# Four small reorderings in a chain of eleven transformer stages

**Profile.** One profiled execution on the slowest core, in us unless ns is written; L12 is line 12 of the kernel. 1 busy time (PEld: TensorE's weight loads), 2 busy tenths in 40 slices (PEclk: granted clock), 3 DMA queues, 4 the chain that ended last, 5 costly groups with the idle time before them and its releaser, 6 DMA issues.

```text
span 107.4 us, 2377 instructions; the slowest of 8 cores (106.0 to 107.4 us)
## 1 busy us (share of the span) xinstructions
PE 96.0 (89%) x877; PEld 72.3 (67%) x882; DVE 55.1 (51%) x248; ACT 60.1 (56%) x188; POOL 24.0 (22%) x65
## 2 busy tenths in 40 slices
PE   6949999999999889989789999897998999999970
PEld 2437987688797448469568569456765677488970
DVE  6416864464053695279998525465731443204282
ACT  5613813288446492347769549572813496459650
POOL 7720202000244050200887720210002000212000
PEclk9999999999999999999999999999999999999998
DMA  3699999989100000000000000000000000000000
GB/s 73 138 209 325 348 316 323 379 290 336 80 3 3 6 0 0 0 0 0 0 0 9 3 0 0 0 0 6 0 0 0 6 0 3 0 0 0 6 0 24
DMA packets 1884, 7.75 MB, mean 72 GB/s; under 512 B 464, under 2 KB 1232, under 8 KB 1488
## 3 DMA queue, kind: packets, MB, share of 16 engines
q1 hardware_dynamic: 1728, 7.53, 22.6%
q10 hardware_dynamic: 144, 0.07, 0.2%
HBM read 7.53 MB, written 0.07 MB: 71 GB/s over the span
## 4 chain that ended last, share of the span: by engine, by line
PE 67%; ACT 10%; DVE 8%; DMA 5%; issue 5%; POOL 2%; SPq 1%; DVEq 0%; ACTq 0%
PE PS L893 7%; PE PS L1127 6%; DMA W<-in_w 5%; PE PS L1157 5%; PE PS L906 5%; PE PS L1106 4%; PE PS L1136 4%; PE PS L1166 3%; DVE MX L1634 3%; PE PS L889 3%; ACT square L594 3%; PE PS L1399 2%; PE PS L959 2%; PE PS L965 2%; PE PS L1152 2%
## 5 line engine op out<-in xcount | busy, mean ns | idle before, releaser
L457 POOL TENSOR_TENSOR rstd<-var_eps,minus_half 128x1 f32<-128x1 f32 x10 | 5.6, 556 | 49.3 <-ACT square L594 49.3
L1634 DVE TENSOR_REDUCE MX<-PS 128x4 f32<-128x512 f32 (+2 forms) x20 | 9.8, 545 | 5.4 <-PE PS L1106 4.3
L1569 DVE TENSOR_TENSOR ZT<-XT,PS 128x128 f32<-128x128 f32 x8 | 2.3, 288 | 17.9 <-PE PS L965 9.3
L889 PE MATMUL PS<-zero_b 128*128 128x512 bf16 x28 | 9.8, 448 | 1.5 <-POOL zero_b L446 0.9
L589 ACT ACT_TABLE_LOAD x8 | 10.3, 1283 | 0.1
L693 ACT ACTIVATE E<-PS,MX 128x128 f32<-128x128 f32 (+2 forms) x24 | 6.0, 341 | 7.5 <-DVE MX L1634 7.5
L1127 PE MATMUL PS<-FIRST,MX 128*128 128x128 f32 (+1 forms) x48 | 7.1, 278 | 0.6 <-DVE MX L1634 0.4
L1127 PEld LDWEIGHTS PS<-FIRST,MX 128*128 128x128 f32 (+1 forms) x48 | 5.2, 141 | 1.6 <-DVE MX L1634 1.6
L889 PEld LDWEIGHTS PS<-zero_b 128*128 128x128 bf16 x33 | 3.7, 121 | 3.9 <-issue 2.3
L1136 PE MATMUL PS<-FIRST,E 128*77 128x128 f32 (+1 forms) x34 | 5.6, 279 | 0.6 <-ACT E L693 0.2
L594 ACT ACTIVATE square<-PS 128x129 f32<-128x129 f32 x9 | 2.5, 279 | 6.4 <-PE PS L893 6.4
(11 more groups left out here) (314 smaller groups left out, 245.9 us busy)
## 6 DMA issues: line engine op xcount, KB each, us to landing
W<-in_w SPq DMA_DIRECT2D x1, 2052.5 KB, 22.9
W<-in_w SPq DMA_DIRECT2D x1, 1920.0 KB, 13.6
W<-in_w SPq DMA_DIRECT2D x1, 1600.0 KB, 18.4
W<-in_w SPq DMA_DIRECT2D x1, 768.0 KB, 9.1
W<-in_w SPq DMA_DIRECT2D x1, 320.0 KB, 6.5
W<-in_w SPq DMA_DIRECT2D x1, 192.0 KB, 5.6
W<-in_w SPq DMA_DIRECT2D x1, 128.0 KB, 3.6
TABLES<-in_tables SPq DMA_DIRECT2D x1, 128.0 KB, 14.6
```

The source lines that it names most:

```text
L457: pool.tensor_tensor(rstd[:, :], var_eps[:, :], minus_half[:, :], ALU.pow).then_inc(rstd_done.sem, 1)
L889: pe.matmul(bank(at, 0, 512), zero_b[:, :].broadcast_to([P, P]), zero_b[:, :].broadcast_to([P, 512]), start=True, stop=True)
L1634: dve.tensor_reduce(MX[:, c, :], bank(c, 0, CH * n).rearrange("p (h k) -> p h k", h=CH), AX.X, ALU.max, negate=True).then_inc(max_done.sem, 1)
```

**Timings so far.**

- time, median of 3 executions: 109.29 us (108.95 to 109.29)
- time of the profiled execution: 109.17 us
- its span, slowest core: 107.4 us
- PE busy, share of the span: 96.0 us, 89%
- PEld busy (weight loads): 72.3 us, 67%
- ACT busy: 60.1 us, 56%
- DVE busy: 55.1 us, 51%
- POOL busy: 24.0 us, 22%
- share of the chain that ended last: PE 67%, ACT 10%, DVE 8%, DMA 5%, issue 5%, POOL 2%
- filler multiplies (`idle`, L889): 28 in the trace, 9.8 us busy, mean 448 ns
- ACT table loads (L589): 8, mean 1283 ns
- granted TensorE clock, by core: 0.996 to 1.0

**Reference program.**

```python
# layer 1, first part: window attention
qkv = jnp.roll(h @ w_qkv + b_qkv, -SHIFT, axis=1)        # windows of 64 tokens
attn = softmax(q @ k.T / sqrt(D)); o = jnp.roll(attn @ v, SHIFT, axis=1)
x = x + gate * (o @ w_so + b_so)
...
# layer 3
nx = layer_norm(x, gamma, beta)
evidence = softmax(nx @ Wq @ (bank @ Wk).T * H ** -0.5) @ (bank @ Wv)
combined = concat([nx, evidence, anchor])
router_probs = softmax(combined @ router_W + router_b)
h = silu(combined @ e_w1 + e_b1)                         # three experts, 256 wide
routed = sum((h @ e_w2 + e_b2) * router_probs)
g = sigmoid(silu(combined @ gate_w1 + gate_b1) @ gate_w2 + gate_b2)
return x + g * (routed @ out_w + out_b)
```

**Patch.** ScalarE copies the output weights of layer 1 ahead of the table load of the window stage's exponential, not behind it, and TensorE's two fillers there stand ahead of the waits, in another bank. The column `fold` (the shift of the next LayerNorm through the query weights) is computed behind the last values of the window stage, in bank 1, and one filler is gone. In the LayerNorm of p = 8 the four fillers give way to the products that open the router's and the gate's sums and to the bias of the MLP's output; the zeroing of their bank moves there too from the LayerNorm of p = 9. At the end the gate is multiplied to the experts' sum once, not to the first two and the third separately.

```diff
@@ -214,7 +214,6 @@
         XS = sb("XS", [P, P])
         RM = sb("RM", [P, P])
         TH = sb("TH", [P, P])
-        TL = sb("TL", [P, P])
         XO = sb("XO", [P, P])
         PS = ctx.enter_context(nc.psum_tensor("PS", [P, 8, 512], fp32))
 
@@ -618,6 +617,7 @@
             def keep_weights(p):
                 if p == 3:
                     keep_out(1, 0, 0)
+                    preload(ACT.Exp, p)
                 if p == 4:
                     keep_m2(1, 2, None)
                 if p == 6:
@@ -818,8 +818,6 @@
                     modulate(p)
                 elif kind in NORMED:
                     scale_turned(p)
-                if kind == WINDOW:
-                    preload(ACT.Exp, p)
                 if kind == GLU:
                     preload(ACT.Silu, p)
                 keep_weights(p)
@@ -1029,11 +1027,13 @@
                     m2_product(2, 1, BSET).then_inc(made["m2_2_made"], 1)
                 if p == 8:
                     hidden_first(p)
-                    idle(1, BSET)
+                    open_router()
                     turn_rows(p)
-                    idle(1, BSET)
+                    open_logits()
                     spread(p)
-                    idle(2, BSET)
+
+                    add_bias(2, "m2")
+                    logits_part(2, False)
                 if p == 9:
                     open_experts(0)
                     turn_rows(p)
@@ -1289,9 +1289,9 @@
 
             def window_attention(p):
                 project(p)
+                idle(2, 2)
                 pe.wait_ge(kept["out1_kept"], 1)
                 pe.wait_ge(kept["fold_kept"], 1)
-                idle(2, 0)
                 scores(p)
                 idle(3, BQ)
                 attention_biases(p)
@@ -1314,14 +1314,13 @@
                 values(p, 2)
                 pe.wait_ge(pt_last_ready[0].sem, pt_last_ready[0].count(p))
                 values(p, 3, j1=2)
-
-                pe.matmul(bank(3, 400, 400 + WIDE), w(1, "q"), shift_of(p + 1).broadcast_to([P, WIDE]), start=True,
-                          stop=True).then_inc(made["fold_made"], 1)
                 turn_over(p)
                 pe.wait_ge(pt_last_ready[1].sem, pt_last_ready[1].count(p))
                 values(p, 3, stop=True, j0=2)
+
+                pe.matmul(bank(1, 0, WIDE), w(1, "q"), shift_of(p + 1).broadcast_to([P, WIDE]), start=True,
+                          stop=True).then_inc(made["fold_made"], 1)
                 m2_product(1, 0, 2)
-                idle(1, 0)
                 add_output(p)
 
             def top_attention(p):
@@ -1400,7 +1399,8 @@
                     if kind == GLU:
                         ins = pe.matmul(bank(BHID[j], P, 2 * P), w(l, "m1", (HID + j) * P), HT[:, :], start=True, stop=True)
                     ins.then_inc(fc1_done.sem, 1)
-                add_bias(l, "m2")
+                if p != 8:
+                    add_bias(l, "m2")
                 for j in range(HID):
                     done = glu_ready if kind == GLU else act_done
                     pe.wait_ge(done.sem, done.count(p, j + 1))
@@ -1425,23 +1425,23 @@
 
             def open_experts(step):
 
-                if step == 0:
-                    pe.matmul(bank(BQ, 0, 512), zero_b[:, :].broadcast_to([P, P]), zero_b[:, :].broadcast_to([P, 512]),
-                              start=True, stop=False, skip_group_check=True)
                 pe.matmul(bank(step, EXPERT_AT, EXPERT_AT + P), BE[:, step:step + 1].broadcast_to([P, P]), ident,
                           start=True, stop=False, skip_group_check=True)
 
             def open_router():
-                logits_part(2, False)
+
+                pe.matmul(bank(BQ, 0, 512), zero_b[:, :].broadcast_to([P, P]), zero_b[:, :].broadcast_to([P, 512]),
+                          start=True, stop=False, skip_group_check=True)
+                pe.matmul(last_gate, vcol(3, "gate2").broadcast_to([P, P]), ident, start=False, stop=False,
+                          skip_group_check=True)
+
+            def open_logits():
                 pe.matmul(router_logits, vcol(3, "router").broadcast_to([P, P]), ident[:, 0:NE], start=False,
                           stop=False, skip_group_check=True)
-                pe.matmul(last_gate, vcol(3, "gate2").broadcast_to([P, P]), ident, start=False, stop=False,
-                          skip_group_check=True)
 
             def proto():
                 pe.wait_ge(zt_ready.sem, zt_ready.count(PROTO_AT) - 1)
                 pe.matmul(bank(BXT, 0, NC), ZT[:, :], QK3[:, :], start=False, stop=True).then_inc(ps_done, 1)
-                open_router()
                 pe.wait_ge(h_ready.sem, h_ready.count(PROTO_AT))
                 for j in range(NHB - 1):
                     hidden_part(j, 0)
@@ -1799,23 +1799,17 @@
                 dve.wait_ge(tanh_ready, 1)
                 dve.wait_ge(router_step, 8)
                 dve.tensor_scalar(TH[:, :], TH[:, :], 1.0, rt[:, 4, 2:3], ALU.add, ALU.mult).then_inc(sigmoid_ready, 1)
-                for e in range(1, NE - 1):
+                for e in range(1, NE):
                     dve.wait_ge(expert_done, e + 1)
                     dve.wait_ge(mix_done, e)
                     dve.scalar_tensor_tensor(RM[:, :], expert(e), weight[e], RM[:, :], ALU.mult,
                                              ALU.add).then_inc(mix_done, 1)
                 dve.wait_ge(sigmoid_ready, 1)
-                dve.tensor_scalar(TL[:, :], TH[:, :], weight[NE - 1], 0.5, ALU.mult, ALU.mult).then_inc(sigmoid_ready, 1)
-                dve.wait_ge(mix_done, NE - 1)
-                dve.tensor_tensor(RM[:, :], RM[:, :], TH[:, :], ALU.mult).then_inc(mix_done, 1)
+                dve.wait_ge(mix_done, NE)
+                dve.scalar_tensor_tensor(RM[:, :], RM[:, :], 0.5, TH[:, :], ALU.mult, ALU.mult).then_inc(mix_done, 1)
                 dve.wait_ge(ready["x_saved"], 1)
-                dve.wait_ge(mix_done, NE)
-                dve.scalar_tensor_tensor(RM[:, :], RM[:, :], 0.5, XS[:, :], ALU.mult, ALU.add).then_inc(mix_done, 1)
-                dve.wait_ge(sigmoid_ready, 2)
-                dve.wait_ge(expert_done, NE)
-                dve.tensor_tensor(XO[:, :], expert(NE - 1), TL[:, :], ALU.mult).then_inc(mix_done, 1)
-                dve.wait_ge(mix_done, NE + 2)
-                dve.tensor_tensor(XO[:, :], XO[:, :], RM[:, :], ALU.add).then_inc(out_ready, 1)
+                dve.wait_ge(mix_done, NE + 1)
+                dve.tensor_tensor(XO[:, :], RM[:, :], XS[:, :], ALU.add).then_inc(out_ready, 1)
 
             value_pads()
             for p, kind in enumerate(PHASES):
@@ -1853,7 +1847,7 @@
                     over_window(p)
                     normalise_turned(p)
                     dve.wait_ge(made["fold_made"], 2)
-                    dve.tensor_tensor(q_bias[0:32, :], PS[0:32, 3, 400:401], vcol(1, "q", 0, 1, 0, 32),
+                    dve.tensor_tensor(q_bias[0:32, :], PS[0:32, 1, 0:1], vcol(1, "q", 0, 1, 0, 32),
                                       ALU.add).then_inc(kept["fold_kept"], 1)
                 if kind == TOP:
                     top_16(p)
```

**Effect.** The kernel now needs 1.2% less time.

The kernel takes 107.91 us (107.76 to 107.95, median of 3 runs) instead of 109.29 us. The ratio is 0.9881, with a 95% interval of 0.9849 to 0.9913, so between 0.95 and 1.65 us are saved. The profiled execution has a span of 106.0 us on its slowest core instead of 107.4.

What follows compares the result with a forecast made beforehand. The prediction took a chain of short dependent steps over four engines, not any engine's throughput, as the bound. Gains of 0.4 + 0.3 + 0.35 + 0.2 = 1.25 us, less 0.1 us, gave 108.15 us (107.6 to 108.8).

Steps and rivals of the forecast that it cites:

- collisions: Whole kernel: 0.1 us taken off the summed gains for small collisions, since little could be lost on the way.
- The scores of the window attention: Window attention: with the weight copies ahead of the table load and fillers filling the gap, 0.4 us saved.
- The fold's column: Window attention: the fold, 0.35 us in the chain, moves behind the last values in a filler's place; 0.3 us saved.
- The LayerNorm of the last MLP: New products replacing four fillers just fit, may cost 0.1 us, which the MLP gives back by losing its bias.
- the held-up spread: LayerNorm of the last MLP: products in place of four fillers may hold the spread by 0.1 us.
- The prototype stage: Hidden products begin some 0.55 us earlier, PE no longer holds up PW's transpose; 0.35 us reach the end.
- a wait for ScalarE and VectorE: Prototype stage: the rest of the earlier start, beyond the 0.35 us gain, turns into this wait.
- The end: Behind the last expert: three dependent operations of about 0.3 us, some 1.05 us instead of 1.28; 0.2 us saved.
- The other side, TensorE's clock: Prototype stage: fewer fillers lower the clock, products take twice as long, about 109.8 us; a slower kernel got 0.05.

**Why the prediction was right, and which of its terms were off.**

The main cause is the shortening of a chain of dependent steps by 1.09 us: steps that the next one needs no longer stand in an engine's list behind work that it does not need. The stretch from the start of the first key projection to the start of the last VectorE step fell from 97.76 to 96.67 us (medians of eight cores, each within 0.08 us), while TensorE's busy time stayed near 96 us (96.0 and 95.5) and its granted clock at 0.995 to 1.0. It adds up from parts measured alone: 0.56 us with the window stage's edits alone, 0.46 us with the opening products and the bias moved alone, and 0.06 us with the new mix alone. The forecast was 108.15 us (107.6 to 108.8) and the time 107.91 us. Its sum of gains was 1.25 us less 0.1 us, the chain gave 1.09 us, and the kernel's time fell by 1.38 us, with 0.95 to 1.65 us in the interval. In the profiled executions the 0.29 us above the chain's share lie ahead of the first key projection, in the same code, where the slowest core of a run started between 7.01 and 7.36 us. So part of the timed gain may be no effect of the change. Seven more runs of the kernel before, taken beside the experiments, had a median of 109.02 us, 1.11 us above the changed kernel, which fits the chain.

That the forecast sum came so near is in part luck. Three terms were too high, by 0.05, 0.09 and 0.13 us; against that stood a gain of 0.11 us in the MLP that the forecast had cancelled against a loss which did not come, and the 0.1 us taken off for collisions, of which no run shows any.

- **The scores of the window attention, forecast 0.4 us, measured 0.35.** The step was that the scores wait for the weight copies behind a 1.28 us table load, and that TensorE then runs two fillers. That holds, but it is a sum that either half breaks. With the fillers alone moved ahead of the wait, the copies still late, the first exponential came 3.62 us after XT (ScalarE's copy of the transposed x, from which the stage starts) instead of 3.97; with the copies alone moved it came after 3.62 us too.
- **The fold's column, forecast 0.3 us, measured 0.21.** The step was that this product of 0.35 us stands in TensorE's chain ahead of the last values and can run behind them. The mechanism was right and the size was not. The chain before showed 0.35 us for the fold and 0.13 us for the transpose of the sums behind it; without the fold, that transpose took 0.26 us of the chain. The fold had hidden part of the transpose, so 0.48 us became 0.26 us and not 0.13.
- **The LayerNorm of the last MLP, forecast a loss of 0.1 us and an equal gain in the MLP.** The step was that the new products in the fillers' place hold up the spread, TensorE's product that brings each token's factor to all rows. The loss did not come: the product that multiplies XT with it followed XT by 0.46 us before and after. The MLP gained 0.11 us where its two bias products had stood: between the last GELU and the next LayerNorm's square ScalarE was idle for 0.68 us before and 0.58 after. With the opening products and the bias moved alone, the stage took 4.07 us instead of 4.18 as well. The step that failed is the held-up spread.
- **The prototype stage, forecast 0.35 us, measured 0.35.** The step was that TensorE's list held up the transpose of PW, the softmax over the prototypes. A kernel with only that transpose put one product earlier, and not one instruction less, gained 0.20 us of the 0.35; my expectation for it, that the list's length was nearly all and 0.1 us at most would come, was wrong. The shorter list brought the rest by the same way: it let the transpose start 0.38 us after PW's step, and not 0.67 or, in that kernel, 0.45, and VectorE's copy of the transpose was complete 3.46 us after XT, not 3.80 or 3.58. Behind the copy the three kernels took 0.47 to 0.50 us. The prediction said that a wait for ScalarE and VectorE would follow; TensorE's weight loads pause 0.20 us ahead of the transpose, and by its list what it waits for there is PW.
- **The end, forecast 0.2 us, measured 0.07.** The mis-sized term is the three dependent steps behind the last expert's product, forecast at 1.05 us together. They took 1.15 us from the first start to the last end, and the first began 0.04 us after the product. It also began 0.10 us after the VectorE step ahead of it had ended (at 102.78), so the product may not be what released it. The steps lasted about as forecast, 0.36, 0.30 and 0.29 us; between them lie 0.10 and 0.09 us. In each gap the chain shows a wait of VectorE's sequencer (DVEq): the step has two waits there, and the one for the step before it is an instruction of its own, while the other was met long before. Where a step of the old mix had one wait, the gap was 0.03 us, as these rows of the chain before show:

```profile
104.50 0.03 issue
104.53 0.02 DVEq L1812
104.55 0.05 issue
104.60 0.06 DVE RM L1813
...
104.81 0.30 DVE XO L1816
105.10 0.02 issue
105.13 0.29 DVE XO L1818
```

L1813 has two waits and begins 0.10 us behind its producer; L1818 has one and begins 0.03 us behind. Two such gaps account for about 0.13 us, as much as the end fell short of. That is read from the traces; no run took the second waits away or changed their order. With the new mix alone the time from the first expert's VectorE step to the last one fell from 1.84 to 1.77 us too, so the other edits took nothing from this term.

The Trainium skill ("Perfetto Trace Analysis", Sequencer-only Instruction) says that of such an instruction the waiting for a semaphore and the semaphore's way to the other engines are not in the bar that the profiler draws. The rows agree: only 0.02 of the 0.10 us is drawn as the sequencer's, the rest is "issue".

- **The other side, TensorE's clock.** The rival was that with fewer fillers the clock falls in the prototype stage. It did not fall: the granted clock was 0.995 to 1.0 on every core, with four fillers fewer in the LayerNorm of the last MLP and one fewer in the window stage (weight loads of fillers: 33 in the trace before, 28 after).

**What to carry to other kernels.**

When an engine waits and then does work that needs no wait, the two times add. Putting the work ahead of the wait saved as much here as curing the wait, 0.35 us each, and both together no more. In a chain of four engines, ask of each instruction in an engine's list whether the next consumer waits for it: the order alone, with nothing removed, brought 0.20 us here. And compare kernels between fixed points inside the trace, core by core. Distances agreed within 0.12 us over the eight cores of a run, where their starts differed by up to 1.35 us.

**What the runs showed of the hardware.**

A VectorE step with two waits, of which the one that came last was an instruction of the sequencer's own, started 0.09 to 0.10 us after the step that it depends on; a step with one wait started 0.03 us after it. The 0.06 to 0.07 us between the two are a fifth of a step of 0.3 us. And a table load of 1.28 us began 0.02 us after the activation before it, and the next activation 0.02 us after its end, with no further pause.
